# Macaron layer on one core: first loads placed between the stores, weight splits moved off GpSimd, third stage's statistics taken in the linear core, carry added by VectorE, state steps reordered

## The chip, the cores and the metric

The kernel runs on one core of a Trainium2 chip. The metric is device microseconds for one execution; lower is better. Engine names as in the profile: PE is TensorE (PEld its weight loads), DVE is VectorE, ACT is ScalarE, POOL is GpSimd, SP is the queue that issues most transfers (SPq, ACTq and POOLq are the parts of an engine that issue its transfers).

## The reference

Sixteen sequences of 256 tokens with 128 features go through a macaron block: half a transformer layer (softmax attention and a mixture of experts), a linear attention, and the same half layer again.

```python
def ffn(x, ...):                       # x: 16 x 256 x 128
    h = layernorm(x, ln1_scale, ln1_shift)
    x = x + attention(h)               # 16 heads of 8, causal softmax, @ wo + bo
    h = layernorm(x, ln2_scale, ln2_shift)
    return x + moe_ff(h)               # 8 experts, top 2 of softmax, silu(h w1) * (h w2) @ w3

def attn(x, Wq, Wk, Wv, Wo):           # linear attention
    q, k = elu(x @ Wq.T) + 1, elu(x @ Wk.T) + 1
    v = x @ Wv.T                       # all in 16 heads of 8
    out = q . cumsum(k v) / clip(q . cumsum(k), 1e-6)
    return out @ Wo.T

x = x + 0.5 * ffn(_layernorm(x), ...)
x = x + attn(_layernorm(x), ...)
x = x + 0.5 * ffn(_layernorm(x), ...)
```

## The kernel before, in words

Each engine has its own program, written out by hand; they meet only at semaphores, and every engine and every transfer queue works in order. A batch is one sequence (B = 16), cut into two blocks of 128 tokens (T = 2). There are three phases: soft (n = 0), linear (n = 1), soft (n = 2). After each soft phase come the experts (`experts`, 39 tiles of 256 rows). In the linear phase, `front_of_added` first adds the experts' rows to x (`add_pair`, two batches at a time).

A phase has a front and a core. The **front** goes over the batches: `front_norm` (DVE), `front_turn` (PE transposes), `front_ht` (DVE), `front_v` and `front_qk` (PE), then each product is kept as a high and a low half-precision part: `v_high`, `qk_high` on ACT, `v_low`, `qk_low` on DVE. The q and k parts go to DRAM: the high part by ACT's queue (`store_high`, two transfers a batch), the rest by SP's queue (`store`, four transfers a batch). They come back in another layout (`load`: six transfers a batch into qst, kst and v_hl) into a ring of RB = 3 buffers. All of SP's stores of a phase stand ahead of its first load; the load of batch b >= 3 waits until batch b - 3 has been used. `qk_high` of batch b waits until the stores of batch b - 3 have landed, and ACT leaves the front only when all stores have.

The front's layernorm needs rows of `rs`: DVE takes the statistics in three parts (`STATS`: 6, 8 and 18 blocks; `front_stats`), POOL makes the reciprocal roots (`front_rstd`, nine operations a part).

In the linear front, the first block of a batch leaves a state to the second: `front_keys` (PE transposes k), `keys_out` (ACT), `front_state` (PE, k times v), `state_own` (DVE masks it, tile pos), `front_carry` (PE, q times the state), `carry_out` (ACT, into `carried`, which lies in n2_all).

The **core** goes over batches and four groups of heads (`iteration`). Soft: `natural` (PE scores), `maxima` (DVE), `turned` (PE), `exps` and `p_high` (ACT), `p_low` (DVE), `values` (PE), then the back steps of earlier batches. Linear: `products` (PE), `exps` (ACT, a Relu), `p_low` (DVE), `values` (PE, which begins with a product of `carried` and ident, line 475), `pv_read` (ACT), `back_context` (DVE), `back_turn` (PE), `ctx_turned` (ACT), `back_wo` (PE), `back_add` (DVE). DVE's linear core runs batches 4 to 12 in a hardware loop and the others written out.

Two things happen once, in phase 0. The experts' weights come in as float32 and are split by POOL (`split_weights`); their staging area lies in n2_all, so w3 is loaded only when w1 and w2 are split. And 20 MB of DRAM rows (`xs`) are set to zero by 21 transfers (`clear_rows`) that SP issues after the first three loads; the first `scatter` of POOL waits for them.

Of the kernel before, what the change touches and what calls it, by code (L numbers as in the profile page):

```python
# [16 lines left out]
ALU = mybir.AluOpType  # L17
# [14 lines left out]
STORES = 16 * 6  # L32
LOADS = 16 * 6
# [9 lines left out]
ZR = 15  # L43
ZN = -(-ROWS // (ZR * P))
# [28 lines left out]
def build(nc, x, Wq, Wk, Wv, Wo, ln1_s, ln1_b, wq, wk, wv, wo, bo, ln2_s, ln2_b, gate_w, w1, w2, w3, out):  # L73
# [5 lines left out]
    with ctx:  # L79
# [61 lines left out]
        zeros = sb("zeros", [P, ZR * RW])  # L141
# [62 lines left out]
        stage = n2_all[:, :, :].rearrange("p a b -> p (a b)")  # L204
        stage12 = stage[:, 0:E * 2 * HID].rearrange("p (e w h) -> p e w h", e=E, w=2)
        stage3 = stage[:, 0:E * HC * P].rearrange("p (e c d) -> p e c d", e=E, c=HC)

# [26 lines left out]
        phases = [dict(shared, n=n, soft=soft, w=0 if soft else 1, back_links=4 if soft else 2,  # L234
# [44 lines left out]
        def _(pe):  # L279
# [185 lines left out]
            def values(ph, b, g, place):  # L465
# [7 lines left out]
                if g % 2 == 0 and not ph["soft"]:  # L473
                    n = bass.ds(T * b + g // 2, 1)
                    nc.tensor.matmul(bank_pv[:, H // 2 * VC:H * VC].rearrange("p (h d) -> p h d", d=VC)[:, :, 0:VS],
                                           ident[:, :], carried[:, n, :].rearrange("p a (h d) -> p (a h) d", d=VS),
                                           start=True, stop=False, skip_group_check=True)
                all_blocks = (((0, 0),), ((0, 2), (1, 1))) if ph["soft"] else (((0, 0),), ((1, 1),))
                for j in range(GH):
                    h = GH * g + j  # L480
                    for tq, blocks in enumerate(all_blocks):
                        o = (tq * (H // 2) + h % (H // 2)) * VC
                        todo = [(src, tk, c) for tk, c in blocks for src in parts_of(ph, g)]
                        for i, (src, tk, c) in enumerate(todo):
                            ins = nc.tensor.matmul(bank_pv[:, o:o + VC], src[:, c, j, :],  # L485
                                                   v_hl[:, place[0], tk, h, :], start=(i == 0 and ph["soft"]), stop=(i == len(todo) - 1),
# [120 lines left out]
            for n, ph in enumerate(phases):  # L607
                attention(ph)
                if ph["soft"]:
                    pe.wait_ge(w_split, 4)  # L610
                    experts(mixtures[n // 2])
# [3 lines left out]
        def _(sc):  # L615
# [51 lines left out]
            def front_step(ph, b):  # L667
# [8 lines left out]
                store_high(ph, b)  # L676
# [48 lines left out]
            def y_hat(ph, b):  # L725
# [5 lines left out]
                sc.wait_ge(ph["rstd"], 3)  # L731
# [18 lines left out]
            def h2_turned(ph, b):  # L750
# [3 lines left out]
                                     scale=ln[:, 2:3], bias=ln[:, 3:4]).then_inc(ph["emptied"], 1)  # L754

# [31 lines left out]
            def attention(ph):  # L787
                front(ph)
                iteration(ph, 0, place=0)
                iteration(ph, 1, place=1, turn=1)  # L790
                iteration(ph, 2, place=2, turn=2)
                iteration(ph, 3, place=3, turn=0)
# [71 lines left out]
        def _(ve):  # L864
# [730 lines left out]
```

## Time and profile before

| | |
|---|---|
| time, median of 3 runs | 1428.02 us (1427.84 to 1429.0) |
| the profiled execution's own time | 1432.02 us |
| its span, first to last instruction | 1430.3 us |
| PE busy | 1023.2 us (72%) |
| DVE busy | 1088.3 us (76%) |
| ACT busy | 763.7 us (53%) |
| POOL busy | 543.4 us (38%) |
| mean granted TensorE clock | 0.875 of full speed |

No engine is busy all the time; what counts is the chain of waits from stage to stage. The stages of the span, in us: first front to 99, first soft core and its end to 450, experts to 582, linear front to 709, linear core to 863, third front to 935, second soft core and its end to 1269, experts to 1402, last additions. The profiled execution took 4.0 us more than the median of the timed runs.

### The profile page before, as it was taken

The numbers are of one execution on the slowest core, as the hardware profiler recorded it, in microseconds if no ns is written. First come the engines' busy times: TensorE is split into PE (matmuls) and PEld (weight loads), VectorE is DVE, ScalarE is ACT, GpSimd is POOL, SyncE is SP. The second block draws the span as 40 slices with busy tenths as digits, with TensorE's granted clock in tenths as the row PEclk, the third lists the DMA queues.
The fourth block names the chain that finished last, engine by engine and source line by source line (L and its number), as shares of the span: only waits on it lengthen the run. The fifth ranks groups of instructions, "written<-read, shape, count | busy, mean of one in ns | idle before, by whom it ended". The sixth has DMA issues, their size and how long they took to land.

```text
span 1430.3 us, 33516 instructions
## 1 busy us (share of the span) xinstructions
PE 1023.2 (72%) x11495; PEld 763.8 (53%) x11644; DVE 1088.3 (76%) x2364; ACT 763.7 (53%) x1167; POOL 543.4 (38%) x674
## 2 busy tenths in 40 slices
PE   2458688888863999355688874579888888549980
PEld 1346566666642666244455553457666666436660
DVE  5849699999964888577476665669999999657885
ACT  1117578777752555123355551358777777525550
POOL 2802245555553666300000004002455555536661
PEclk8769899999975999677798886889999999769995
DMA  5369511111001332233321111521111111013326
GB/s 150 80 161 415 190 32 44 45 45 45 30 18 47 86 89 74 80 92 83 101 61 49 56 31 30 144 64 36 43 37 37 45 45 31 19 52 90 86 71 186
DMA packets 142561, 111.56 MB, mean 78 GB/s; under 512 B 16240, under 2 KB 134512, under 8 KB 142448
## 3 DMA queue, kind: packets, MB, share of 16 engines
q1 hardware_dynamic: 119536, 84.99, 19.9%
q0 software_dynamic: 9088, 18.76, 3.8%
q10 hardware_dynamic: 13824, 6.30, 1.7%
q8 instruction: 71, 1.16, 0.3%
q14 instruction: 42, 0.34, 0.1%
HBM read 43.49 MB, written 59.82 MB: 72 GB/s over the span
## 4 chain that ended last, share of the span: by engine, by line
DVE 33%; issue 20%; PE 20%; ACT 9%; POOL 8%; DMA 4%; SPq 3%; DVEq 1%; ACTq 1%; POOLq 0%
DVE negm L1011 7%; POOL ys L1405 4%; DVE negm L1015 3%; PE banks L422 2%; DVE p_lo L1230 2%; DVE x_all L968 2%; DVE p_lo L1023 2%; PE banks L457 2%; DVE xn L880 2%; ACT pf L828 2%; DVE pf L1237 2%; SPq L1496 2%; ACT p_hi L712 2%; PE banks L460 2%; DMA v_hl<-v_all 2%
## 5 line engine op out<-in xcount | busy, mean ns | idle before, releaser
L695 ACT ACTIVATE pf<-banks 128x1536 f32<-128x1536 f32 x128 | 185.6, 1450 | 144.6 <-PE banks L444 140.3
L1023 DVE TENSOR_TENSOR p_lo<-pf,p_hi 128x1536 f16<-128x1536 f32 x128 | 228.4, 1784 | 2.3 <-ACT p_hi L712 2.2
L1011 DVE TENSOR_REDUCE negm<-banks 128x4 f16<-128x1024 f32 x128 | 155.9, 1218 | 53.0 <-PE banks L422 44.2
L1405 POOL DMA_INDIRECT ys<-y_out,dest x156 | 151.1, 969 | 116.6 <-ACT y_out L834 91.7
L712 ACT CAST p_hi<-pf 128x1536 f16<-128x1536 f32 x128 | 188.7, 1474 | 2.0
L1356 POOL DMA_INDIRECT xs<-n_all,slot x128 | 164.8, 1287 | 55.2 <-issue 37.6
L422 PE MATMUL banks<-kst,qst 96*128 96x128 f16 x1536 | 132.3, 223 | 70.4 <-DMA v_hl<-v_all 40.1
L444 PEld LDWEIGHTS banks<-ident,negm 128*128 128x128 f16 x1536 | 122.6, 101 | 82.9 <-issue 10.7
L1382 POOL TENSOR_SCALAR rs<-mv 128x2 f32<-128x2 f32 x32 | 44.3, 1384 | 315.4 <-DVE mv L1066 291.2
L437 PE MATMUL banks<-qst,kst 96*128 96x512 f16 x384 | 152.0, 396 | 2.3 <-ACT pf L695 2.3
L444 PE MATMUL banks<-ident,negm 128*128 128x128 f16 x1536 | 153.2, 223 | 0.4 <-issue 0.4
L422 PEld LDWEIGHTS banks<-kst,qst 96*128 96x128 f16 x1536 | 111.2, 100 | 33.0 <-issue 3.6
L568 PE MATMUL banks<-p_hi,w 128*128 128x256 f16 x624 | 118.9, 278 | 5.1 <-DVE p_lo L1223 5.1
L1365 POOL TENSOR_SCALAR rs<-mv 128x4 f32<-128x4 f32 (+3 forms) x14 | 3.5, 247 | 308.6 <-DVE mv L873 308.6
L485 PE MATMUL bank_pv<-v_hl,p_hi 128*128 128x17 f16 x1792 | 111.0, 171 | 2.4 <-DVE p_lo L1023 1.6
L485 PE MATMUL bank_pv<-v_hl,p_lo 128*128 128x17 f16 x1792 | 110.2, 171 | 0.0
L485 PEld LDWEIGHTS bank_pv<-v_hl,p_hi 128*128 128x128 f16 x1792 | 104.5, 97 | 5.6 <-DVE p_lo L1023 1.8
L485 PEld LDWEIGHTS bank_pv<-v_hl,p_lo 128*128 128x128 f16 x1792 | 98.8, 96 | 2.6 <-issue 1.1
L441 PE MATMUL banks<-maskt,identb 128*128 128x512 bf16 x254 | 99.8, 393 | 0.0
L289 PE MATMUL banks<-ident,xn 128*128 128x128 f32 x96 | 25.1, 359 | 90.1 <-DVE xn L880 79.7
L1015 DVE TENSOR_REDUCE negm<-banks 128x4 f16<-128x512 f32 x128 | 86.8, 678 | 0.0
L568 PE MATMUL banks<-p_lo,w 128*128 128x256 f16 x312 | 86.4, 277 | 0.0
(194 smaller groups left out, 2497.1 us busy)
## 6 DMA issues: line engine op xcount, KB each, us to landing
xs<-zeros SPq DMA_DIRECT2D x20, 975.0 KB, 20.0
x_nats<-xs SPq DMA_DIRECT2D x78, 130.0 KB
qst<-qk_d SPq DMA_DIRECT2D x192, 48.0 KB
kst<-qk_d SPq DMA_DIRECT2D x48, 192.0 KB
pf<-ys SPq DMA_DIRECT2D x32, 256.0 KB, 3.1
v_hl<-v_all SPq DMA_DIRECT2D x48, 136.0 KB
qk_d<-p_hi ACTq DMA_DIRECT2D x96, 64.0 KB, 2.1
qk_d<-p_hi SPq DMA_DIRECT2D x96, 64.0 KB, 2.1
```

Of the source, the lines that this page charges most:

```text
L422: ins = nc.tensor.matmul(banks_n[:, c, j * P:(j + 1) * P], qst[0:KR, place[0], g, j, tq * P:(tq + 1) * P], kst[0:KR, place[0], g, tk * P:( ...
L437: ins = nc.tensor.matmul(banks_t[:, c, :], kst[0:KR, place[0], g, tk * P:(tk + 1) * P], qst[0:KR, place[0], g, :, tq * P:(tq + 1) * P], st ...
L444: ins = nc.tensor.matmul(banks_t[:, c, j * P:(j + 1) * P], negm[:, g % 2, tq, j:j + 1].to_broadcast([P, P]), ident16[:, :], start=False, s ...
L485: ins = nc.tensor.matmul(bank_pv[:, o:o + VC], src[:, c, j, :], v_hl[:, place[0], tk, h, :], start=(i == 0 and ph["soft"]), stop=(i == len ...
L568: ins = nc.tensor.matmul(psum[2 * (t % 2) + w][:, hc * TS:(hc + 1) * TS], w12[:, bass.ds(e, 1), w, pw, hc * P:(hc + 1) * P] .rearrange("p ...
L695: nc.scalar.activation(pf[:, g % 2, :, :, :].rearrange(flat), banks_t[:, :, :].rearrange("p a b -> p (a b)"), ACT.Exp, scale=HD ** -0.5).t ...
L712: nc.scalar.copy(p_hi[:, g % 2, :, :, :].rearrange(flat), pf[:, g % 2, :, :, :].rearrange(flat))\
L1011: nc.vector.tensor_reduce(negm[:, g % 2, 1, :], banks_n[:, 1:3, :].rearrange("p c (h k) -> p h c k", h=GH), AX.XY, ALU.max, negate=True).t ...
L1015: nc.vector.tensor_reduce(negm[:, g % 2, 0, :], banks_n[:, 0, :].rearrange("p (h k) -> p h k", h=GH), AX.X, ALU.max, negate=True).then_inc ...
L1023: nc.vector.tensor_tensor(lo, pf[:, g % 2, :, :, :].rearrange(flat), hi, ALU.subtract)\
L1356: nc.gpsimd.indirect_dma_start(xs, bass.IndirectOffsetOnAxis(ap=slot[:, T * b + t, k:k + 1], axis=0), n2_all[:, T * b + t, :], None).then_ ...
L1405: nc.gpsimd.indirect_dma_start(ys, bass.IndirectOffsetOnAxis(ap=dest[:, t % YB, h:h + 1], axis=0), y_out[:, t % YB, h, :], None).then_inc( ...
```

## The change

1. SP issues the loads of batches 0, 1 and 2 between the stores, after those of batches 6, 9 and 12 (`EARLY`), in every phase.
2. In phase 0, eight of the 21 clearing transfers stand between the stores (after each odd batch), and the weights' loads and the other 13 come after the last store. The zeros tile is a third as wide and is read three times by each transfer. The weights' staging has tiles of its own (`stage12`, `stage3`).
3. The weights are split by ACT (`split_high`: three copies of 128x2048, after iterations 1, 2 and 3 of phase 0) and DVE (`split_low`: three subtractions of 128x2048, at the end of phase 0's core). POOL's four operations are gone.
4. The third phase's statistics are taken in the linear core: `back_add` takes those of the batch that it has just finished, POOL makes its `rs` (`front_rstd` per batch). The third front has no statistics.
5. `carried` is no longer brought into PSUM by two matmuls a batch; `back_context` adds it on DVE.
6. Linear front: `state_own(b - 1)` ends DVE's step b, where `state_own(b - 2)` began it (behind the added pair); PE does `front_turn(b + 2)` ahead of `front_carry(b - 2)`; the high part's stores go by SP's queue (six a batch) instead of ACT's.
7. DVE's linear core is written out for all batches.

```diff
+EARLY = (6, 9, 12)
...
+ZU = 5
...
-        zeros = sb("zeros", [P, ZR * RW])
+        zeros = sb("zeros", [P, ZU * RW])
+        stage12 = sb("stage12", [P, E, 2, HID])
+        stage3 = sb("stage3", [P, E, HC, P])
@@ PE, front_step
             def front_step(ph, b):
                 front_v(ph, b)
                 front_qk(ph, b)
+                if b + 2 < B:
+                    front_turn(ph, b + 2)
                 if not ph["soft"] and b >= 2:
                     front_carry(ph, b - 2, b % 2)
-                if b + 2 < B:
-                    front_turn(ph, b + 2)
@@ PE, values
-                if g % 2 == 0 and not ph["soft"]:
-                    n = bass.ds(T * b + g // 2, 1)
-                    nc.tensor.matmul(bank_pv[:, H // 2 * VC:H * VC].rearrange("p (h d) -> p h d", d=VC)[:, :, 0:VS],
-                                           ident[:, :], carried[:, n, :].rearrange("p a (h d) -> p (a h) d", d=VS),
-                                           start=True, stop=False, skip_group_check=True)
@@ ACT, front_step
-                store_high(ph, b)
+                if ph["soft"]:
+                    store_high(ph, b)
@@ ACT
+            def split_high(n):
+                if n < 2:
+                    es = slice(4 * n, 4 * n + 4)
+                    sc.wait_ge(w12_in, 16 * 4)
+                    nc.scalar.copy(w12[:, es, :, 0, :], stage12[:, es, :, :]).then_inc(w_split, 1)
@@ DVE, front_step
             def front_step(ph, b):
-                if not ph["soft"] and b >= 2:
-                    state_own(ph, b - 2)
                 v_low(ph, b)
...
                 qk_low(ph, b)
+                if not ph["soft"] and b >= 1:
+                    state_own(ph, b - 1)
@@ DVE, back_context, linear
                 else:
+                    of_rest = pv_sb[:, 1, :, 0:VS].rearrange("p (a h) d -> p a h d", a=2)
+                    c.link(nc.vector.tensor_tensor(of_rest, of_rest, carried[:, bass.ds(T * b, T), :]
+                                                   .rearrange("p a (h d) -> p a h d", d=VS), ALU.add))
@@ DVE, back_add, linear
                     nc.vector.tensor_tensor(x_all[:, b, :, :], src, x_all[:, b, :, :], ALU.add)\
                         .then_inc(ph["emptied"], 1)
+                    ve.wait_ge(ph["emptied"], fill_no(ph, b, "b3") + 1)
+                    for t in range(T):
+                        ins = nc.vector.bn_stats(st2[:, t, :], x_all[:, bass.ds(b, 1), t, :].rearrange("p a d -> p (a d)"))
+                    c.link(ins)
+                    apart(ve)
+                    for t in range(T):
+                        ins = nc.vector.bn_aggr(mv2[:, t, :], st2[:, t, :])
+                    c.link(ins)
+                    nc.vector.tensor_copy(mv[:, bass.ds(T * b, T), :], mv2[:, :, :]).then_inc(phases[2]["stats"], 1)
                     return
@@ DVE, attention, end of the core
                 back_context(ph, B - 1)
+                if ph is phases[0]:
+                    split_low(0)
                 back_add(ph, B - 1)
                 if ph["soft"]:
                     place_of(ph, B - 2)
                     x_step(ph, B - 1)
+                    if ph is phases[0]:
+                        split_low(1)
                     choose(ph, B - 1)
+                    if ph is phases[0]:
+                        split_low(2)
                     place_of(ph, B - 1)
@@ POOL, front_rstd
-                parts = STATS if ph["soft"] else PAIR_STATS
+                parts = (STATS, PAIR_STATS, [range(T * b, T * (b + 1)) for b in range(B)])[ph["n"]]
@@ SP, store
+                own = () if ph["soft"] else ((0, qk_hi),)
                 for k, parts in ((0, ((1, qk_hi), (2, qk_lo))), (1, ((1, qk_lo), (2, qk_hi)))):
-                    for r, src in parts:
+                    for r, src in own + parts:
@@ SP, attention, behind store(ph, b)
+                    if ph is phases[0] and b % 2:
+                        clear_rows([b // 2])
+                    if b in EARLY:
+                        load(ph, EARLY.index(b))
+                if ph is phases[0]:
+                    load_experts()
+                    clear_rows(range(B // 2, ZN))
+                for b in range(RB, B):
                     load(ph, b)
-                    if ph is phases[0] and b == RB - 1:
-                        load_w3()
-                        clear_rows()
```

SP's queue in phase 0 (qk_d the DRAM copy of q and k, xs the rows to be cleared, n_all and stage the weights' staging). Before, from the last store of batch 15 to the load of batch 3:

```order
L1496 DMA qk_d<-p_hi 16x8x256
L1508 DMA qst<-qk_d 24x4x256 x4
L1511 DMA kst<-qk_d 96x4x256
L1513 DMA v_hl<-v_all 128x544
...
L1487 DMA n_all<-L_ffn_w 128x4x128 x4
L1479 DMA xs<-zeros 128x1950 x20
L1479 DMA xs<-zeros 128x260
L1508 DMA qst<-qk_d 24x4x256 x4
```

Now, from the last store of batch 9 to the stores of batch 10, and then from the last store of batch 15 to the load of batch 3:

```order
L1517 DMA qk_d<-p_hi 16x8x256
L1496 DMA xs<-zeros 384x1x650
L1529 DMA qst<-qk_d 24x4x256 x4
L1532 DMA kst<-qk_d 96x4x256
L1534 DMA v_hl<-v_all 128x544
L1517 DMA qk_d<-p_hi 16x8x256
...
L1496 DMA xs<-zeros 384x1x650
L1503 DMA stage<-L_ffn_w 128x4x256 x4
L1507 DMA stage<-L_ffn_w 128x4x128 x4
L1496 DMA xs<-zeros 384x1x650 x12
L1496 DMA xs<-zeros 128x260
L1529 DMA qst<-qk_d 24x4x256 x4
```

The first loads stand among the stores, and 13 clearing transfers instead of 21 stand ahead of the load of batch 3, with all of the weights' loads.

DVE in the linear front, one even step with its added pair (x_all gets the experts' rows, st and mv are statistics, pos is the masked state, v_all, ht, xn, pf and p_lo are the batch's own steps). Before:

```order
L914 TENSOR_TENSOR p_lo<-pf,p_hi 128x512
L968 SCALAR_TENSOR_TENSOR x_all<-pf,prob,x_all 128x128 x8
L869 BN_STATS st<-x_all 128x6 x4
L873 BN_AGGR mv<-st 128x2 x4
L897 TENSOR_TENSOR pos<-bank_mx,own 128x144
L920 TENSOR_TENSOR v_all<-banks,v_all 128x32x8
L890 COPY ht<-banks 128x256
```

Now:

```order
L920 TENSOR_TENSOR p_lo<-pf,p_hi 128x512
L903 TENSOR_TENSOR pos<-bank_mx,own 128x144
L975 SCALAR_TENSOR_TENSOR x_all<-pf,prob,x_all 128x128 x8
L875 BN_STATS st<-x_all 128x6 x4
L879 BN_AGGR mv<-st 128x2 x4
L926 TENSOR_TENSOR v_all<-banks,v_all 128x32x8
L896 COPY ht<-banks 128x256
```

The masked state, for which PE's `front_carry` waits, is made ahead of the added pair instead of behind it.

DVE in the linear core, from one batch's addition to x to the context of the batch behind it (rden, num and cx make the context from pv_sb). Before:

```order
L1052 TENSOR_TENSOR x_all<-bank_mx,x_all 128x256
L1027 SCALAR_TENSOR_TENSOR p_lo<-banks,p_hi 128x1024 x2
L1041 TENSOR_SCALAR rden<-pv_sb 128x32
L1042 TENSOR_TENSOR num<-pv_sb 128x256
L1043 RECIPROCAL rden<-rden 128x32
```

Now:

```order
L1063 TENSOR_TENSOR x_all<-bank_mx,x_all 128x256
L1067 BN_STATS st<-x_all 128x6 x2
L1071 BN_AGGR mv<-st 128x2 x2
L1073 COPY mv<-mv 128x4
L1033 SCALAR_TENSOR_TENSOR p_lo<-banks,p_hi 128x1024 x2
L1048 TENSOR_TENSOR pv_sb<-pv_sb,n_all 128x16x9
L1050 TENSOR_SCALAR rden<-pv_sb 128x32
```

Five statistics instructions come in ahead of p_lo, and the addition of the carry ahead of rden.

## Rows read from the trace of the kernel before

**Rows 1.** Page: a group of instructions (busy us, mean ns), an issue group (us to landing)

```profile
L1023 DVE TENSOR_TENSOR p_lo<-pf,p_hi 128x1536 f16<-128x1536 f32 x128 | 228.4, 1784 | 2.3 <-ACT p_hi L712 2.2
...
qk_d<-p_lo SPq DMA_DIRECT2D x96, 64.0 KB, 2.1
```

**Rows 2.** Timeline, first front (start us, us, instruction, [idle before <-releaser])

```profile
51.42 10.60 POOL L1327 TENSOR_SCALAR w<-n_all 128x4096 f16<-128x4096 f32 x1
51.52 10.58 DVE L880 TENSOR_SCALAR xn<-x_all,mv,rs 128x128 f32<-128x128 f32 x1
```

**Rows 3.** Timeline of SP's queue, first front and after

```profile
33.01 5.19 SPq L1496 DMA_DIRECT2D qk_d<-p_hi  x2
...
91.11 1.24 SPq L1496 DMA_DIRECT2D qk_d<-p_lo  x2
92.39 0.60 SPq L1496 DMA_DIRECT2D qk_d<-p_hi  x1
...
101.49 2.31 SPq L1487 DMA_DIRECT2D n_all<-L_ffn_w  x4
103.84 32.38 SPq L1479 DMA_DIRECT2D xs<-zeros  x21
```

**Rows 4.** Timeline, first batches of the first core

```profile
106.88 1.45 ACT L695 ACTIVATE pf<-banks 128x1536 f32<-128x1536 f32 x1 [20.34 <-PE banks L444]
109.87 3.91 DVE L1023 TENSOR_TENSOR p_lo<-pf,p_hi 128x1536 f16<-128x1536 f32 x1 [0.59 <-ACT p_hi L712]
161.71 1.06 PE L422 MATMUL banks<-kst,qst 96*128 96x128 f16 x8 [10.78 <-DMA v_hl<-v_all]
```

**Rows 5.** Windows: PE, PEld, DVE, ACT, POOL busy (x), PEclk, DMA share, GB/s

```profile
108.00:112.00 4.00, 3.03 (x31) 2.04 (x31) 3.41 (x3) 3.34 (x4) 3.46 (x1) 1.00 1.01 416
```

**Rows 6.** Timeline of POOL, end of the first core

```profile
401.43 0.72 POOL L1384 TENSOR_TENSOR rs<-rs,half 128x2 f32<-128x2 f32 x1
...
418.22 2.20 POOL L1384 TENSOR_TENSOR rs<-rs,half 128x2 f32<-128x2 f32 x1
```

**Rows 7.** Timeline of DVE, linear front, from one added pair to the next

```profile
639.26 2.44 DVE L968 SCALAR_TENSOR_TENSOR x_all<-pf,prob,x_all 128x128 f32<-128x128 f32 x8
...
642.94 0.27 DVE L897 TENSOR_TENSOR pos<-bank_mx,own 128x144 f32<-128x144 f32 x1
...
644.58 0.42 DVE L890 COPY ht<-banks 128x256 f32<-128x256 f32 x1 [1.04 <-PE banks L289]
...
649.12 0.43 DVE L920 TENSOR_TENSOR v_all<-banks,v_all 128x256 f16<-128x256 f32 x1 [0.90 <-ACT onehot L652]
...
653.17 1.00 DVE L968 SCALAR_TENSOR_TENSOR x_all<-pf,prob,x_all 128x128 f32<-128x128 f32 x3
```

**Rows 8.** Timeline of PE, first instruction of the linear core

```profile
709.01 0.58 PE L457 MATMUL banks<-qst,kst 96*128 96x512 f16 x1 [3.94 <-DMA v_hl<-v_all]
```

**Rows 9.** Timeline of the linear core: ACT's Relu of group 1 in three batches, PE, DVE

```profile
766.14 1.02 ACT L701 ACTIVATE p_hi<-banks 128x1024 f16<-128x1024 f32 x1 [0.80 <-PE banks L460]
...
774.46 1.02 ACT L701 ACTIVATE p_hi<-banks 128x1024 f16<-128x1024 f32 x1 [0.45 <-PE banks L460]
...
784.24 1.02 ACT L701 ACTIVATE p_hi<-banks 128x1024 f16<-128x1024 f32 x1 [0.42 <-PE banks L460]
...
792.12 0.54 PE L475 MATMUL bank_pv<-n_all,ident 128*128 x2
...
793.50 1.22 DVE L1027 SCALAR_TENSOR_TENSOR p_lo<-banks,p_hi 128x1024 f16<-128x1024 f32 x1 [1.62 <-ACT p_hi L701]
```

**Rows 10.** Timeline of the third front and the first exponential behind it

```profile
869.79 1.11 DVE L880 TENSOR_SCALAR xn<-x_all,mv,rs 128x128 f32<-128x128 f32 x4 [4.94 <-POOL rs L1376]
...
874.68 0.59 ACT L632 CAST p_hi<-banks 128x512 f16<-128x512 f32 x1 [1.22 <-PE banks L307]
...
929.07 0.60 SPq L1496 DMA_DIRECT2D qk_d<-p_hi  x1
...
943.15 1.45 ACT L695 ACTIVATE pf<-banks 128x1536 f32<-128x1536 f32 x1 [19.14 <-PE banks L444]
```

More of the change, by code:

```diff
@@ L485, in values @@
                             ins = nc.tensor.matmul(bank_pv[:, o:o + VC], src[:, c, j, :],
-                                                   v_hl[:, place[0], tk, h, :], start=(i == 0 and ph["soft"]), stop=(i == len(todo) - 1),
+                                                   v_hl[:, place[0], tk, h, :], start=(i == 0), stop=(i == len(todo) - 1),
                                                    skip_group_check=True)
@@ L788, in attention @@
                 front(ph)
[L789 to L792, printed above, removed]
+                for b in range(4):
+                    iteration(ph, b, place=b, turn=b % 3)
+                    if ph is phases[0] and b:
+                        split_high(b - 1)
                 if ph["soft"]:
@@ L1149, in attention @@
                 else:
-                    with ve.Fori(4, B - 3, 3) as b:
-                        for n in range(3):
-                            iteration(ph, b + n, turn=1 + n)
-                    for n in (B - 3, B - 2):
+                    for n in range(4, B - 1):
                         iteration(ph, n, turn=n)
@@ L1411, in attention @@
             def attention(ph):
-                if ph["soft"]:
-                    front_rstd(ph, 0)
-                    front_rstd(ph, 1)
-                    front_rstd(ph, 2)
-                else:
+                if ph is phases[0]:
+                    for part in range(3):
+                        front_rstd(ph, part)
+                if not ph["soft"]:
                     for pair in range(PAIRS):
                         front_rstd(ph, pair)
+                    for b in range(B):
+                        front_rstd(phases[2], b)
                 if ph is phases[0]:
                     core_constants()
-                    split_weights()
                     nc.gpsimd.iota(n2_all[:, :, P], pattern=[[2 * P, NT]], base=0, channel_multiplier=2,
@@ L1469, in _, with clear_rows, load_experts @@
             load_tokens(1, slice(STATS[0][-1] // T + 1, B))
-            for e0 in (0, 4):
-                for k, src in enumerate((w1, w2)):
-                    sy.dma_start(stage12[:, e0:e0 + 4, k, :], src[e0:e0 + 4].rearrange("e d h -> d e h"))\
-                        .then_inc(w12_in, 16)
-            def clear_rows():
-                sy.wait_ge(cleared, 1)
-                for n in range(ZN):
-                    rows = min(ZR, ROWS // P - ZR * n)
-                    sy.dma_start(xs[n * ZR * P:n * ZR * P + rows * P, :].rearrange("(p r) d -> p (r d)", p=P),
-                                 zeros[:, 0:rows * RW]).then_inc(blank, 16)
-            def load_w3():
-                sy.wait_ge(w_split, 2)
+            def clear_rows(ns):
+                for n in ns:
+                    rows = min(ZR, ROWS // P - ZR * n)
+                    if rows > ZU:
+                        src = zeros[:, :].unsqueeze(1).to_broadcast([P, rows // ZU, ZU * RW])
+                    else:
+                        src = zeros[:, 0:rows * RW]
+                    sy.dma_start(xs[n * ZR * P:n * ZR * P + rows * P, :].rearrange("(p r) d -> p (r d)", p=P), src)\
+                        .then_inc(blank, 16)
+            def load_experts():
+                for e0 in (0, 4):
+                    for k, src in enumerate((w1, w2)):
+                        sy.dma_start(stage12[:, e0:e0 + 4, k, :], src[e0:e0 + 4].rearrange("e d h -> d e h"))\
+                            .then_inc(w12_in, 16)
                 for c in range(HC):
```

54 lines of the change are left out of this document (25 added, 29 removed).

## The prediction

> **What bounds the kernel now.** I read the page's busy shares first: no engine is full, so the time lies in waits between stages, and the chain of waits shows where. I then followed the timeline of each engine through the five places that the change touches.
>
> First front: POOL's split of the weights runs for 10.60 us, and a DVE instruction that begins 0.1 us later on other tiles ends when POOL's does [rows 2]: DVE stands still, and the front with it. Behind the front, SP issues its last store at 92.39 us, then three loads, then the w3 loads and 21 clearing transfers [rows 3]. The first exponential starts at 106.88 us, ACT having been idle for 20.34 us, and a p_lo beside POOL's second split takes 3.91 us [rows 4] against a mean of 1.784 [rows 1]. The load of batch 3 stands behind the clears, which run at 416 GB/s and fill the transfer engines [rows 5]; PE waits 10.78 us for it, until 161.71 us [rows 4].
>
> Linear front: two batches take 13.9 us, from one added pair to the next (653.17 - 639.26), and DVE waits in them for PE's turn (1.04 us, because PE does the carry first and the carry's state comes behind the added pair) and for ACT's copy of v (0.90 us) [rows 7]. The linear core then starts 3.94 us late, on a load [rows 8]. In that core the period is 8.32 us once and 9.78 us once (766.14, 774.46, 784.24) [rows 9].
>
> Third front: DVE waits 4.94 us for POOL's roots at the start, and twice more behind it; the last store is issued at 929.07 us and the first exponential starts at 943.15 us [rows 10].
>
> **The change part by part.** Times are those of the profiled execution.
>
> *First front and first core.* Without POOL's lock and with more to issue, SP's queue should become the front's limit. A store takes 0.64 us from one issue to the next (91.11 to 92.39 holds two), so four take 2.56; a triple of loads took 92.99 to 101.49, 2.83 each; a clear 32.38 / 21 = 1.54 [rows 3]. That last value is with the queue full; the lower bound is a store's 0.64. I take 1.54, the same instruction. Batch 1's stores begin at 37.6 (the second of the two issues that end at 38.20 [rows 3]). From there: 15 x 2.56 = 38.4, seven clears 10.8, three loads 8.5: the last store is issued at 95.3 and has landed at 97.4, with 2.1 us of landing [rows 1]. PE can start earlier, since batch 0 is loaded by then and the last q and k parts hang only on batch 12's stores, some 12 us of issues earlier; the core's first 8 us (99 to 106.88) fit in. First exponential at 97.4: 9.5 us earlier (16 with the short clear).
>
> Now batch 3. Behind the last store come one clear (to 96.8), 3.1 MB of weights and 12.1 MB of clears, 15.3 MB at 416 GB/s [rows 5] = 36.7 us, to 133.5; then 0.5 MB of load and 2.1 of landing: 137. The same sum for the kernel before (21.1 MB from 103.84) gives 158 where 161.7 was measured; I add those 3.7: 140.6. PE would want batch 3 at 150.9 (161.71 - 10.78) less 9.5 less two locked p_lo (2 x 2.1) = 137.2, so the clears still end last. **Gain 21** of the 161.71; bounds 13 (clears in thirds at 0.8 of the rate) and 28 (short issue of clears).
>
> Against it: ACT's three copies of 2048 columns cost 1.45 x 2048 / 1536 = 1.93 us each [rows 4]. The first lies in the wait for batch 3, the other two ahead of exponentials of a core where DVE is nearly full: **+2** (0 to 4). DVE's three subtractions cost 1.784 x 2048 / 1536 = 2.4 us each [rows 1]. The first lies under PE's and ACT's back steps, the last under POOL's scatters. The middle one starts just when POOL makes the last batch's roots, which the scatters are queued behind. POOL's root was seen at 0.72 us alone and 2.20 beside a DVE subtraction [rows 6]; I take **+2** (0 to 5).
>
> *Linear front.* With the state ahead of the pair, the carry no longer waits for the pair; with the turn ahead of the carry, ht is ready; without issues on ACT, v is copied in time. The 1.94 us of waits in a pair of batches [rows 7] go at best; DVE's own work of 12 us remains as the limit. Queued behind the moved carry is the Exp of the next batch on ACT, and DVE waits for that, but in the even step the added pair covers it. There are five such cycles; I take 1.5 us each, **-7.5** (0 to -9.7). SP's six stores a batch, 3.8 us, stay under a step of 6.
>
> *Start of the linear core.* The loads are in early; what is late next is ACT's wait for the last six stores, 3.8 + 2.1 us behind the last qk_low, about when the last carry is out. **-3.5** of 3.94 [rows 8].
>
> *Linear core.* Per batch one of the two carry matmuls lies on the path (0.54 / 2 = 0.27 us [rows 9]) and goes; the addition on DVE comes onto it, ahead of rden, with a size like that of pos, 0.27 us [rows 7]. The statistics are some 0.9 us of DVE (four stats and four aggregates fit between 641.70 and 642.94 [rows 7], so half is 0.62, and a copy); DVE idles 1.62 us ahead of that p_lo [rows 9], which covers them. Without that cover they would cost 0.9 x 16 = 14 us. Writing the loop out takes register work from DVE that the idle time covers already: nothing. I take **+2** for POOL's new work beside it (0 to 16, below).
>
> *Third front.* With norms at 869.79 as now and nothing between them and batch 0, its high part is ready at 875.3 (874.68 + 0.59 [rows 10]), the low one about 0.6 later; SP starts at 875.9 and needs 16 x 2.56 + 8.5 = 49.5 us, to 925.4; landed 927.5, and PE again has its first 8 us ready. The first exponential moves from 943.15 to 927.5: **-16** (-8 if the core's start cannot overlap, -18 if the roots of two blocks come earlier than those of six).
>
> Sum: -21 + 2 + 2 - 7.5 - 3.5 + 2 - 16 = -42. The profiled execution would take 1432.0 - 42 = 1390; it lay 4.0 above the median, so the median goes from 1428.0 to **1386 us**. A measurement here can tell about 0.2%, 2.9 us, from no change.
>
> **A rule against it.** DVE and POOL stop each other here: DVE's 10.58 us beside POOL's 10.60 [rows 2], and POOL's 2.20 for 0.72 [rows 6]. The Trainium skill, SBUF — State Buffer, section Who interferes with whom, says that VectorE with two inputs in SBUF and a GpSimd instruction that reads SBUF exclude each other for a whole instruction. By that rule the new addition and the two products behind it can each wait for one of POOL's nine operations a batch; the sum would be about 14 worse. The trace agrees that each can hold the other; no run here shows it in the linear core, where POOL had nothing to do.
>
> **Rivals.**
> *POOL in the way.* POOL now makes roots in every batch of the linear core: two of 0.72 us [rows 6] and seven short ones of some 0.25, 3.2 us a batch. If one root and one short one, 1 us, falls on the path from p_lo to the context, 16 us come back less the 2 counted: **1400**. For it: DVE's lock. Against: POOL starts at the statistics, and most of its work should end before the context.
> *The other side.* The same place, all of POOL's time on the path: 3.2 x 16 = 51 us less 2, **1435**. It decides from 2.7 us a batch on (42 / 16). Against: POOL itself waits when DVE is first [rows 6].
> *The clears keep what the front gives.* If the stores wait behind clears in one queue, or the thirds run much slower, the first phase gains nothing: **1407**. For it: the engines are full while clears run [rows 5]. Against: stores, clears and loads of that front need less transfer time than SP needs to issue them.
> *The clock.* If PE's clock holds in every batch of the linear core, its period is the 8.32 us that one batch shows and not 9.78 [rows 9]; with some 12 long ones, 17 us less: **1369**. Against: PE has less work there, and idles longer ahead of the context.
>
> **How the numbers follow.** Forecast 0.60 (1376 to 1396), POOL in the way 0.14, clears 0.08, clock 0.13, other side 0.03; 0.02 for no change. The range 1367 to 1405 holds the forecast, the clock's and POOL's case and leaves out the clears' and the slow side, with a margin for two cases at once. Faster 0.95, same 0.02, slower 0.03.
>
> **What would show it.** In the trace after: SP's stores, clears and loads back to back through both soft fronts, and the first exponentials near 97 and, in the third front, some 16 us earlier against its start. PE's wait for batch 3 still on a load, ending near 140. An added pair every 12.4 us. A linear core as long as before, 154 us, with no DVE instruction in it that ends with POOL's. I am wrong if SP's queue stands still with transfers outstanding, if ACT still waits for PE at the core's start, or if the period in the linear core passes 10 us.

## The result

The changed kernel takes 1405.1 us (median of four runs, 1402.4 to 1413.4), the kernel before 1428.5: a ratio of 0.985, 95% interval 0.982 to 0.988. That is 23 us faster where 42 were forecast. The profiled execution is the slowest of the four (1413.4 us, span 1411.7), so its stages are read beside a second profile of the same kernel (experiment 1, span 1405.6). The stages end, in order, at the first added pair of rows, the first Relu of the linear core, the last addition to x, the first exponential of the third phase, and the end:

| change against before, us | forecast | after | second profile |
|---|---|---|---|
| first phase and experts (585.6 before) | -17 | -2.7 | -4.1 |
| linear front, to the core's first Relu (125.4) | -11 | -17.5 | -17.4 |
| linear core (151.6) | +2 | +12.6 | +9.4 |
| third front (80.6) | -16 | -14.2 | -14.4 |
| the rest (487.2) | 0 | +3.2 | +1.8 |
| span (1430.3) | -42 | -18.6 | -24.7 |

Two terms are wrong, the first phase and the linear core; the linear front gained more than forecast. The timeline of SP's queue in the first front, after, answers to [rows 3]:

```profile
83.67 0.60 SPq L1496 DMA_DIRECT2D xs<-zeros  x1
84.32 0.64 SPq L1517 DMA_DIRECT2D qk_d<-p_hi  x1
85.00 2.91 SPq L1517 DMA_DIRECT2D qk_d<-p_lo  x2
...
101.43 0.60 SPq L1517 DMA_DIRECT2D qk_d<-p_hi  x1
...
112.51 27.84 SPq L1496 DMA_DIRECT2D xs<-zeros  x13
...
145.35 0.75 SPq L1534 DMA_DIRECT2D v_hl<-v_all  x1
```

A clear is issued in 0.60 us, but the pair of stores behind it takes 2.91 instead of 1.24. The last store goes out at 101.43 (forecast 95.3). The windows behind it (columns as in [rows 5]) and the timeline of ACT and PE:

```profile
124.00:136.00 12.00, 11.81 (x176) 9.34 (x179) 11.50 (x18) 11.54 (x13) 0.00 (x0) 1.00 1.04 370
```

```profile
103.51 1.45 ACT L691 ACTIVATE pf<-banks 128x1536 f32<-128x1536 f32 x1 [12.46 <-DMA qk_d<-p_hi]
156.04 1.06 PE L422 MATMUL banks<-kst,qst 96*128 96x128 f16 x8 [11.54 <-DMA v_hl<-v_all]
```

The clears move 370 GB/s with the transfer engines full, where the wide tile moved 416. Before the first exponential ACT waits for stores to land, and PE takes up batch 3 at 156.0, not 140.6: it still waits 11.54 us for it, against 10.78 before [rows 4].

The linear front did better than forecast. DVE from one added pair to the next:

```profile
630.69 2.43 DVE L975 SCALAR_TENSOR_TENSOR x_all<-pf,prob,x_all 128x128 f32<-128x128 f32 x8
...
638.22 0.41 DVE L926 TENSOR_TENSOR v_all<-banks,v_all 128x256 f16<-128x256 f32 x1
638.55 0.41 DVE L896 COPY ht<-banks 128x256 f32<-128x256 f32 x1
...
642.34 2.43 DVE L975 SCALAR_TENSOR_TENSOR x_all<-pf,prob,x_all 128x128 f32<-128x128 f32 x8
```

The pair takes 11.65 us (13.9 before [rows 7]), with no wait ahead of v or ht. Linear core, DVE:

```profile
788.11 0.41 DVE L1063 TENSOR_TENSOR x_all<-bank_mx,x_all 128x256 f32<-128x256 f32 x1
788.56 0.49 DVE L1067 BATCH_NORM_STATS2 st<-x_all 128x6 f32<-128x128 f32 x2
...
790.14 1.23 DVE L1033 SCALAR_TENSOR_TENSOR p_lo<-banks,p_hi 128x1024 f16<-128x1024 f32 x1 [0.50 <-ACT p_hi L697]
...
793.00 0.32 DVE L1048 TENSOR_TENSOR pv_sb<-pv_sb,n_all 128x144 f32<-128x144 f32 x1
793.35 0.19 DVE L1050 TENSOR_SCALAR rden<-pv_sb 128x32 f32<-128x32 f32 x1
...
798.40 0.41 DVE L1063 TENSOR_TENSOR x_all<-bank_mx,x_all 128x256 f32<-128x256 f32 x1
...
799.76 0.17 DVE L1073 COPY mv<-mv 128x4 f32<-128x4 f32 x1
799.84 1.22 DVE L1033 SCALAR_TENSOR_TENSOR p_lo<-banks,p_hi 128x1024 f16<-128x1024 f32 x1
```

The batch takes 10.29 us (788.11 to 798.40). Behind the second addition DVE goes straight through statistics and p_lo: it no longer waits there. In the trace of before, the wait at this place is 1.24 to 1.62 us in ten of the fourteen batches that have it, and 0.26 in the other four. In those four TensorE's granted clock from the addition to p_lo was 1.00 (2.4 GHz); in nine of the ten it was 0.55 to 0.94 in the mean (between 1.2 and 2.4 GHz), and in one, with a wait of 1.24, also 1.00. One of the four, and the windows (columns as in [rows 5]) of this place and of the one in [rows 9]:

```profile
773.38 0.41 DVE L1052 TENSOR_TENSOR x_all<-bank_mx,x_all 128x256 f32 x1
774.04 1.22 DVE L1027 SCALAR_TENSOR_TENSOR p_lo<-banks,p_hi 128x1024 f16<-128x1024 f32 x1 [0.26 <-ACT p_hi L701]
```

```profile
773.30:774.10 0.80, 0.80 (x11) 0.41 (x8) 0.55 (x3) 0.71 (x1) 0.00 (x0) 1.00 0.00 0
791.40:793.50 2.10, 2.10 (x24) 1.43 (x23) 0.48 (x2) 1.02 (x1) 0.00 (x0) 0.73 0.00 0
```

The third front came nearly as forecast (timelines of SP and ACT, to set beside [rows 10]):

```profile
919.32 0.60 SPq L1517 DMA_DIRECT2D qk_d<-p_hi  x1
...
921.39 1.45 ACT L691 ACTIVATE pf<-banks 128x1536 f32<-128x1536 f32 x1 [11.00 <-DMA qk_d<-p_hi]
```

### The profile page after: what moved, and what is told of

Same layout as the page of the kernel before. It is cut to its first block, busy times and chain, and to the rows that moved or that the text cites. A ratio compares the mean times of both kernels' runs of the same rounds, so it can differ in the third digit from the quotient of the medians.

```text
span 1411.7 us, 33469 instructions
## 1 busy us (share of the span) xinstructions
PE 1022.9 (72%) x11433; PEld 754.4 (53%) x11580; DVE 1083.2 (77%) x2399; ACT 768.5 (54%) x1170; POOL 549.7 (39%) x787
## 4 chain that ended last, share of the span: by engine, by line
DVE 34%; issue 20%; PE 14%; ACT 10%; SPq 8%; POOL 8%; DMA 4%; DVEq 1%; ACTq 1%; POOLq 0%
DVE negm L1017 6%; SPq L1517 4%; POOL ys L1423 4%; DVE negm L1021 2%; DVE p_lo L1263 2%; ACT pf L834 2%; SPq L1496 2%; DVE pf L1270 2%; DVE x_all L975 2%; PE banks L422 2%; DVE p_lo L1033 2%; PE banks L457 2%; ACT p_hi L708 2%; ACT yb L729 1%; PE banks L460 1%
## 5 line engine op out<-in xcount | busy, mean ns | idle before, releaser
L1029 DVE TENSOR_TENSOR p_lo<-pf,p_hi 128x1536 f16<-128x1536 f32 x128 | 223.8, 1749 | 6.8 <-ACT p_hi L708 6.8
L1383 POOL TENSOR_SCALAR rs<-mv 128x2 f32<-128x2 f32 (+4 forms) x27 | 6.2, 228 | 236.6 <-DVE mv L1073 144.8
L828 ACT CAST p_hi<-pf 128x256 f16<-128x256 f32 x78 | 31.6, 405 | 92.2 <-DVE pf L1270 92.2
```

The costliest lines, as they stand in the source:

```text
L1029: nc.vector.tensor_tensor(lo, pf[:, g % 2, :, :, :].rearrange(flat), hi, ALU.subtract)\
```

## The experiments

The theories: (A) the clears cost the first phase because of where they stand, and the core is long because of VectorE's own order; (B) GpSimd's roots beside VectorE, or TensorE's clock, make the core long. Each experiment starts from the changed kernel if nothing else is said. Ratios are to the kernel before, run beside it; "core" is the linear core as in the table.

| | median us | ratio, interval | core us | first exponential |
|---|---|---|---|---|
| again | 1407.4 | 0.985 (0.983-0.986) | 161.0 | 102.5 |
| stats_gap | 1400.6 | 0.980 (0.978-0.982) | 156.2 | 102.9 |
| carry_pe | 1398.2 | 0.979 (0.977-0.981) | 154.3 | 102.1 |
| clear_late | 1399.1 | 0.980 (0.978-0.981) | 160.1 | 102.8 |
| none_front | 1392.9 | 0.973 (0.971-0.975) | 164.3 | 89.4 |
| zeros_wide | 1399.4 | 0.978 (0.976-0.980) | 163.4 | 100.8 |
| pool_late | 1415.9 | 0.989 (0.987-0.991) | 160.9 | 102.9 |
| gap_pe_late | 1393.5 | 0.973 (0.971-0.976) | 153.5 | 103.3 |
| dummy_pe | 1406.8 | 0.985 (0.984-0.986) | 161.6 | 101.5 |
| lin_only | 1423.9 | 0.997 (0.996-0.998) | 151.4 | 106.7 |
| other_queue | 1403.4 | 0.983 (0.980-0.985) | 159.5 | 104.2 |
| combined | 1377.6 | 0.964 (0.963-0.966) | 153.4 | 90.9 |

### 1. The same kernel again

> The changed kernel once more, nothing altered. Its six executions so far lie between 1402.4 and 1413.4 us, and the profiled one is the slowest of them. Expected: a median of 1405 us (1402 to 1408). If the 8 us of the profiled execution lie in one stage, this profile shows in which; if all stages vary, the differences between stages below 3 us are not to be read.

Median 1407.4 us (1403.6 to 1409.0), as expected. Of the 6.1 us between the two profiles, 3.2 lie in the linear core (164.2 and 161.0), the rest in three other stages. Kernels whose linear core is the same have cores of 159.5 to 164.3, so single cores differ by some 5 us without a cause in the code.

### 2. Statistics in VectorE's gap

```diff
-                    (bn_stats, bn_aggr, copy in back_add)
+                        p_low(ph, b, g, (turn + g) % 3)
+                        if g == 2 and place > 1:
+                            back_stats(ph, b - 2)
```

> The statistics of the linear core (2 stats, 2 aggregates, a copy: 1.0 us of VectorE) go from between the addition to x and p_lo of group 0 to between p_lo of groups 2 and 3, where VectorE stood still for 1.41 us or more. Theory A: VectorE's own order makes the linear core long (165.3 us from PE's first product to the last addition, 153.6 before), 0.78 us a batch by the statistics and 0.36 by the added carry. Then the core becomes 153 to 156 us and the time falls by 10 to 12 us. Theory B: what makes it long is GpSimd's nine operations beside it, or TensorE's clock, which falls because TensorE has less work. GpSimd's work is the same here; then the core stays at 162 or more and the time falls by less than 3 us.

The core is 156.2 us; the time is 7 us less, where theory A had 10 to 12. VectorE's timeline:

```profile
787.10 1.22 DVE L1033 SCALAR_TENSOR_TENSOR pf<-banks,pf 128x1024 f16<-128x1024 f32 x1
788.24 0.47 DVE L1083 BATCH_NORM_STATS2 st<-x_all 128x6 f32<-128x128 f32 x2
...
790.27 1.23 DVE L1033 SCALAR_TENSOR_TENSOR pf<-banks,pf 128x1024 f16<-128x1024 f32 x1 [0.96 <-ACT pf L697]
791.41 0.41 DVE L1062 TENSOR_TENSOR x_all<-bank_mx,x_all 128x256 f32<-128x256 f32 x1
793.01 2.50 DVE L1033 SCALAR_TENSOR_TENSOR p_lo<-banks,p_hi 128x1024 f16<-128x1024 f32 x2 [1.19 <-ACT p_hi L697]
```

In the gap the statistics cost VectorE nothing: it still waits 0.96 us behind them, and it waits 1.19 where they stood. The core ends just outside what A allowed (153 to 156), and far from B's 162.

### 3. The carry by TensorE again

```diff
-                    c.link(nc.vector.tensor_tensor(of_rest, of_rest, carried[...], ALU.add))
+                    nc.tensor.matmul(bank_pv[...], ident[:, :], carried[:, n, :]..., start=True, stop=False)
...
```

> The carry is again brought into PSUM by TensorE's two products a batch, and VectorE's addition is gone; all else as in the changed kernel. Theory A (VectorE's order): 0.36 us a batch leave its loop, less the product that comes onto TensorE's path; the linear core becomes 160 to 162 us of 165.3 and the time falls by 3 to 6 us. Theory B, with the clock as the cause (TensorE idles because the products are gone): the core falls to 154 to 156 us, some 10 us. If the products on TensorE cost as much as the addition: no change.

The time is 9.2 us less and the core 154.3, more than A's 3 to 6 and as B's clock would have it. VectorE again waits ahead of both p_lo:

```profile
790.29 0.41 DVE L1065 TENSOR_TENSOR x_all<-bank_mx,x_all 128x256 f32<-128x256 f32 x1
...
792.32 1.23 DVE L1038 SCALAR_TENSOR_TENSOR p_lo<-banks,p_hi 128x1024 f16<-128x1024 f32 x1 [0.50 <-ACT p_hi L702]
793.91 1.22 DVE L1038 SCALAR_TENSOR_TENSOR p_lo<-banks,p_hi 128x1024 f16<-128x1024 f32 x1 [0.37 <-ACT p_hi L702]
795.05 0.17 DVE L1052 TENSOR_SCALAR rden<-pv_sb 128x32 f32<-128x32 f32 x1
```

### 4. TensorE's products beside VectorE's addition

```diff
+                    nc.tensor.matmul(bank_pv[...], ident[:, :], carried[:, n, :]..., start=True, stop=True)
```

> The changed kernel, VectorE's addition of the carry included, and beside it TensorE again makes the two products of carried and ident in each batch of the linear core; their result is overwritten by the products behind them and counts for nothing. Undoing the carry gave the linear core 7 to 10 us (154.3 against 160.1 to 164.3 in six profiles), while VectorE's addition costs 0.36 us a batch, 5.8 in all. Theory A (only VectorE's order counts): the core stays at 160 to 165, or grows by up to 4 us. Theory D (part of the loss is TensorE's clock, granted at 0.82 to 0.84 in the mean of the core where it was 0.85 before, because TensorE works less): with more work on TensorE the granted clock returns to 0.85 and the core falls to 157 to 159 us though nothing was taken away.

The core stays at 161.6 us and the time is that of the changed kernel. The mean granted clock in the core is 0.83 (mean of its 5 us windows), not higher than in the second profile (0.84), though TensorE has its products back; it was 0.85 in carry_pe. So more work on TensorE did not raise the clock here, and theory D falls: what carry_pe won came from taking the addition off VectorE.

### 5. Roots behind the core

```diff
-                    for b in range(B):
-                        front_rstd(phases[2], b)
+                    front_rstd(phases[2], 0)
...
```

> GpSimd makes the roots of the third front once, for all 32 blocks behind the last statistics, instead of nine operations in each batch of the linear core. Theory B (GpSimd beside VectorE makes the core long): the core falls from 161 to 164 us to 153 to 156, and the time by 5 us or more though the roots now come a little later. Theory A (VectorE's own order): the core stays within 2 us of 161 to 164, and the time is the same or up to 4 us longer, since the roots of 32 blocks come behind the last statistics.

The core is 160.9 us without any GpSimd work beside it, within the 159.5 to 164.3 of the cores that have it: GpSimd as the cause in theory B falls. The third front is 10.8 us longer than in the second profile, more than the 4 that I allowed, for VectorE waits for roots of 32 blocks:

```profile
865.96 1.12 DVE L886 TENSOR_SCALAR xn<-x_all,mv,rs 128x128 f32<-128x128 f32 x4 [13.58 <-POOL rs L1394]
```

### 6. Clears behind batch 3's load

```diff
                 if ph is phases[0]:
                     load_experts()
-                    clear_rows(range(B // 2, ZN))
                 for b in range(RB, B):
                     load(ph, b)
+                    if ph is phases[0] and b == RB:
+                        clear_rows(range(B // 2, ZN))
```

> The 13 clearing transfers behind the last store come after the load of batch 3 instead of before it. Theory A: batch 3 is late only because its load stands behind the clears in one queue (TensorE waits 11.5 us for it, until 156.0). Then that wait goes, the load lands before TensorE asks, the clears end near 150, before batch 4 is asked for, and the first phase and the time get shorter by 9 to 11 us. Theory B: the clears are in the way wherever they stand, since they fill the transfer engines for 30 us; then batch 4's load, or the first scatter, waits in its place and the time falls by less than 4 us.

8.3 us less in time; the first added pair comes 8.3 earlier too (573.2 against 581.5). PE's wait of 10.7 us for batch 3 is gone, a wait of 3.9 for a later batch has come, and GpSimd's first scatter now stands 6.53 us for the clears:

```profile
163.60 1.25 POOL L1374 DMA_INDIRECT xs<-n_all,slot  x1 [6.53 <-DMA xs<-zeros]
```

Theory A, with part of the price that theory B named.

### 7. No clears between the stores

```diff
-                    if ph is phases[0] and b % 2:
-                        clear_rows([b // 2])
...
-                    clear_rows(range(B // 2, ZN))
+                    clear_rows(range(4))
                 for b in range(RB, B):
                     load(ph, b)
+                    if ph is phases[0] and b < RB + 2:
+                        clear_rows(range(4, 15) if b == RB else range(15, ZN))
```

> No clearing transfer stands between the stores of the first front any more; of the 21, four stand ahead of the load of batch 3, eleven behind it, six behind the load of batch 4. Theory A: the front of the changed kernel is long because each clear holds the queue for more than its own issue (0.60 us, and some 1.2 us of longer issues of the stores behind it). Then the stores run as in the third front (2.56 us a batch), the first exponential comes near 88 to 91 instead of 102.5, and with batch 3's load no longer behind the clears the time is 16 to 22 us below that of the changed kernel: 1385 to 1391. Theory C: the front is bound by VectorE and ScalarE and the landing of stores by itself; then the first exponential stays at 99 or later, and the time is that of clear_late, 1397 to 1401.

SP's queue runs through the front with only 2.6 us of waits for p_lo behind batch 0, and the first exponential comes at 89.4, 13.1 us earlier (timelines of SP, ACT and GpSimd):

```profile
84.07 1.24 SPq L1517 DMA_DIRECT2D qk_d<-p_hi  x2
85.35 1.93 SPq L1517 DMA_DIRECT2D qk_d<-p_lo  x2
87.33 0.60 SPq L1517 DMA_DIRECT2D qk_d<-p_hi  x1
...
89.40 1.45 ACT L691 ACTIVATE pf<-banks 128x1536 f32<-128x1536 f32 x1 [10.83 <-DMA qk_d<-p_hi]
...
164.66 1.25 POOL L1374 DMA_INDIRECT xs<-n_all,slot  x1 [20.94 <-DMA xs<-zeros]
```

So the eight clears (seven between the stores, one behind the last) cost the front 13 us, 1.6 each, and theory C falls. The time came out at 1392.9, above the 1385 to 1391 expected: the first scatter waits 20.94 us for the last clear. The roots of a later batch are queued behind it on GpSimd, ScalarE waits 8.48 us for them (170.06), and PE 8.4 for ScalarE.

### 8. The wide tile

```diff
-ZU = 5
+ZU = 15
```

> The zeros tile has its old width again (15 rows of 130, read once by each clear, 7800 bytes a partition) instead of 5 rows read three times; all else as in the changed kernel. If the thirds are what makes the clears slow (327 to 376 GB/s behind the last store, 416 before), the 12.1 MB behind the last store take 29 us instead of 33 to 36, the stores behind the clears of the front are held less, TensorE's wait for batch 3 ends 4 to 7 us earlier and the time falls by 4 to 7 us, to 1400 to 1403. If the loads of the weights or the single queue set the rate, nothing changes (1404 to 1408).

1399.4 us, 0.6 better than the range. Same stretch as above:

```profile
124.00:136.00 12.00, 11.69 (x174) 9.04 (x173) 11.58 (x16) 11.46 (x11) 1.80 (x3) 1.00 1.02 414
```

414 GB/s for 370. PE's wait for batch 3 is 5.5 us instead of 10.7 and the first added pair 8.0 us earlier.

### 9. Clears on another queue

```diff
+                    gp.wait_ge(cleared, 1)
+                    for n in range(B // 2):
+                        nc.gpsimd.dma_start(xs[...], zeros[...]).then_inc(blank2, 16)
...
-                    if ph is phases[0] and b % 2:
-                        clear_rows([b // 2])
```

> The eight clears that stand between the stores are issued by GpSimd's queue instead, one behind the other behind the constants of the core (near 50 us); SP's queue holds stores and first loads only, as in none_front, and behind them the weights' loads and 13 clears, as in the changed kernel. Theory A, by the order in the queue (a store stands behind a clear of 1 MB in SP's queue): with the clears in another queue SP issues its stores without a stop, and the first exponential comes at 88 to 92 us instead of 102.5. Theory E, by the transfer engines (the same bytes beside the stores, whichever queue they come from): the stores land as late, and the first exponential stays at 97 to 104. The time follows: 1390 to 1397 by A, 1400 to 1408 by E.

The first exponential comes at 104.2, not at 89.4, although SP's queue holds in the front what it holds in experiment 7. Windows, and ACT in the same stretch:

```profile
60.00:70.00 10.00, 3.05 (x9) 2.15 (x10) 2.08 (x5) 1.00 (x2) 0.00 (x0) 0.50 1.03 378
70.00:80.00 10.00, 0.56 (x3) 0.27 (x2) 0.00 (x0) 0.44 (x1) 0.00 (x0) 0.50 0.97 332
```

```profile
79.56 0.59 ACT L627 CAST p_hi<-banks 128x512 f16<-128x512 f32 x1 [12.01 <-DMA qk_d<-p_hi]
```

The clears fill the transfer engines, the stores land late, and qk_high waits 12.01 us for them. So the bytes on the engines are enough to make the front late (theory E); a clear ahead of a store in SP's own queue is not needed for it. The Trainium skill, DMA: Bandwidth & Descriptors, section Issuing engines are not separate DMA queues, says that transfers run on the same 16 engines whoever starts them; this run agrees.

### 10. The order of steps alone, on the kernel before

```diff
+                if b + 2 < B:
+                    front_turn(ph, b + 2)
                 if not ph["soft"] and b >= 2:
                     front_carry(ph, b - 2, b % 2)
...
+                if not ph["soft"] and b >= 1:
+                    state_own(ph, b - 1)
```

> The kernel before with one part of the change: TensorE's turn ahead of the carry and VectorE's state behind p_lo of the same step in the linear front; the stores of the high part stay on ScalarE's queue, and all loads stay behind the stores. If the order of the steps is what shortens the linear front (17.5 us from the first added pair to the first Relu, 125.4 to 107.9), the added pairs come every 11.7 to 12.4 us instead of 13.9, the batches behind them every 4.1 instead of 5.4, and 11 to 14 us are gained; the other 3.5 belong to the early loads. If ScalarE's issues (its wait ahead of v, 0.90 us in a pair) or the loads are what counts, 5 to 8 us.

The linear front is 117.6 us, 7.8 less; the time is 0.3% less. The first range is missed, the second met. VectorE:

```profile
636.75 2.43 DVE L968 SCALAR_TENSOR_TENSOR x_all<-pf,prob,x_all 128x128 f32<-128x128 f32 x8
...
645.33 0.42 DVE L920 TENSOR_TENSOR v_all<-banks,v_all 128x256 f16<-128x256 f32 x1 [0.97 <-ACT onehot L652]
...
649.22 0.99 DVE L968 SCALAR_TENSOR_TENSOR x_all<-pf,prob,x_all 128x128 f32<-128x128 f32 x3
```

12.47 us a pair, with ScalarE's lateness (0.97) still in it. Between this and the changed kernel lie 9.7 us more. What is left of the change in that stretch is SP's stores and the early loads, which no run takes apart; PE's wait at the core's start, 4.38 us here and 0.37 after, is 4.0 of them.

### 11 and 12. Combinations

Edits 2, 3 and 6 together:

> Three edits at once: statistics between p_lo of groups 2 and 3, the carry again by TensorE, and the 13 clears behind the load of batch 3. If the three gains are independent (6.8, 9.2 and 8.3 us against the changed kernel run beside them), the time is 1407.4 - 24.3 = 1383 us and the linear core about 148 to 150 us. If both edits of the core free the same stretch of VectorE's loop, the core is 152 to 154 us and the time 1388 to 1391.

1393.5 us, core 153.5: the second case for the core, and a time 2.5 above its range. Then edits 2, 3, 7 and 8:

> The changed kernel with four edits: no clears between the stores (four ahead of batch 3's load, eleven behind it, six behind batch 4's), the wide zeros tile, the statistics between p_lo of groups 2 and 3, the carry again by TensorE. If the clears' total transfer time is what held the first scatter and the core in none_front (20 MB in thirds, until 164 us), the wide tile ends them near 146, the first phase ends 20 to 23 us earlier than in the changed kernel, and the core gives 8 to 10 us: 1375 to 1381 us. If the clears hold the first phase wherever they are and however wide, 1384 to 1388.

1377.6 us, ratio 0.964 (0.963 to 0.966): better than both kernels, and where the first case put it, with a first phase 20 us shorter. But the clears don't end near 146: the first scatter still waits 16.25 us for them, until 159.9. The first case is right in the time and not in its reason.

## Why the prediction was wrong

*First front (-9.5): wrong.* The sum let SP's issue times set the front, and against the clears as a rival it said that stores, clears and loads "need less transfer time than SP needs to issue them". The mean share of the engines was below one (0.71 to 0.87 in windows of 10 us from 40 to 100), but a clear of 1 MB fills all 16 for a while (0.97 to 1.06 in the second profile from 84 to 87, behind a clear issued at 83.07), and a store issued then lands late; three batches on, qk_high waits for that store. Measured: 4.4 us gained in the second profile, 17.5 without the clears (experiment 7). So the clears cost 13.1, where the sum had 10.8 for seven: the step failed in its reason, and its price came near by luck, since 1.54 was taken from a full queue. The other 2.8 us of the 5.1 missed stay without the clears too: the same sum without them gives 86.6, measured were 89.4, with 2.6 us in which SP waits for p_lo; the sum had no wait of SP in it.

*Batch 3 (gain 21): wrong.* The clears were taken at 416 GB/s; even the bound of 13, "clears in thirds at 0.8 of the rate", was too high. PE resumed at 156.0 instead of 140.6, a gain of 5.7. By the same sum, 370 GB/s makes 4.6 us of the 15.4 and the later start 6; the other 5 are not taken apart, but from 100 to 112, while the weights were loaded, the engines moved only 254 GB/s. "The clears still end last" was right; experiments 6 and 8 each remove about half of that wait or more. The rival that the clears keep the front's gain (1407, given 0.08) is nearly what happened in this phase. That its time lies 2 us from the median is luck: the linear front gained 6.5 us more than forecast, the linear core lost 7 to 11 more, and the two nearly cancel.

*Splits (+2 and +2): right.* From PE's restart at batch 3 to the first added pair it takes 426.9 us where it took 423.9: 3.0.

*Linear front and the core's start (-7.5 and -3.5): right in kind, too small.* The order of steps alone gives 7.8, near the forecast of 7.5, but partly by luck: the forecast counted on the wait ahead of v as well, and that is still there (0.97). VectorE's own work in a pair is below the 12 us that I called the limit, for a pair takes 11.65. The core's start gives 3.6 (3.94 to 0.37). The other 6 lie in the added pairs (12.47 us in experiment 10, 11.65 after) and in the batches behind the last pair, where the stores of the high part have left ScalarE; I had counted that wait in the pairs only, and no run moves those stores alone.

*Linear core (+2): wrong.* I took the wait of 1.62 us ahead of p_lo [rows 9] as cover for the statistics in every batch and priced the carry separately, as 0.27 off and 0.27 on. No batch of the fourteen waits longer; the mean is 1.14, and the statistics take 1.12 from the addition's end to that of the copy (798.81 to 799.93 in the lines above). The clock granted there was 0.73 of full speed in the mean; in the four batches with a wait of 0.26 it was 1.00. The price of the carry was misread too: the x2 in [rows 9] is one product in two records (64 records for 32 products), so a product is 0.54 us and not 0.27, and the addition on VectorE takes 0.30 to 0.32. And the two edits spend the same slack:

| core, us | carry by TensorE | carry by VectorE |
|---|---|---|
| statistics ahead of p_lo of group 0 | 154.3 | 159.5 to 164.3 |
| statistics in the gap | 153.4, 153.5 | 156.2 |

By single profiles, which differ by up to 5 us, the statistics alone cost 1 and the addition alone 3; together they cost 6 to 11. The medians agree: undoing the statistics' place gains 6.8 us (experiment 2), undoing the addition 9.2 (experiment 3), and undoing both 9.4 (the ratio goes from 0.980 in experiment 6 to 0.973 with all three edits), not 16. The period passed 10 us, a sign that I had named for being wrong; from the second addition to the last but one it is 10.1 to 10.3, whether the clock ahead of p_lo was granted at 1.00 (no wait there) or near 0.5 (a wait of 0.5). The +2 that I had put down for GpSimd is about what the core without either has over before (153.5 to 151.6), but nothing speaks for GpSimd as its cause: experiment 5 takes its work away and the core stays.

So the rule of the Trainium skill that I weighed (SBUF — State Buffer, section Who interferes with whom) costs less here than single cores differ (160.9 us without GpSimd's work, 159.5 to 164.3 with it), and the two rivals named after POOL fall, though the core did grow by some 10 us. (The second would have decided from 2.6 us a batch on, 42 / 16, not 2.7.) How the granted clock and VectorE's order act on each other in the core is not settled: experiment 4 shows only that more work on TensorE doesn't bring the time back.

*Third front (-16): right*, 14.2 to 14.4, with SP's stores back to back. The rest, which the forecast left unchanged, is 1.8 to 3.2 us longer; no run takes that apart.

## What to carry to other kernels

A large transfer that nobody waits for can still delay the small ones issued beside it, whichever of the two queues tried here it came from (eight clears of 1 MB cost this front 13 us): price it by the transfer engines' time, and place it where the next waiting transfer is far off. Before work is put under an engine's wait, look for that wait in the batch where it is shortest, and add up all edits that draw on the same wait. The long gap (here 1.41 us between two p_lo) can be had by moving the work a few instructions on.

## What the runs showed of the hardware

The same bytes went 10% slower when each transfer read a tile of 2600 bytes a partition three times than when it read 7800 bytes once: 370 against 414 GB/s in the same windows, the engines full both times. GpSimd's power on 128x32 takes 5.46 us (experiment 5), on 128x2 0.71 (the changed kernel's linear core): one call for 16 batches is cheaper in all, but in experiment 5, where it stands at the end of a chain, VectorE waited 13.58 us for it and the steps around it.
